# Attention layer on one core: head 0's rows loaded by chunk, one more chunk projected ahead of the heads, the rest in half-size pieces

## What was changed

Head 0's keys and queries are loaded chunk by chunk as each chunk is stored (load_first), instead of all at once after the last store; head 1's loads follow, then the stores of chunk 4, the shift row of head 0, and only then head 2's loads. Chunk 4 is projected in the prologue (EARLY = 5 chunks). Chunks 5 to 7 are projected over four heads each (heads 0 to 11 again); a projection's matmuls take 256 columns instead of 512, a value product is issued in two steps, and the norms move to key block 15. ScalarE waits for chunk 4's last store ahead of its first exponential, since the exponentials overwrite that store's source. The tile `late` is renamed `late_x`. Cut to its core:

```diff
+EARLY = BC + 1
+PARTS_LATE = 4
...
-            return 16 * loads * (g // 3 + 1)
+            first = BC if loads == LOADS_Q else BC * loads
+            return 16 * (loads * (g // 3 + 1) + (first - loads) * (g % 3 == 0))
+        def late_of(g):
+            return EARLY + g // PARTS_LATE, g % PARTS_LATE
+        def late_root_of(g):
+            c = EARLY + g // PARTS_LATE - 1
+            return c if g % PARTS_LATE == 0 and EARLY <= c < CHUNKS else None
...
+            def load_first(c):
+                for t in range(4):
+                    sp.wait_ge(s_store[t], 16 * (c + 1))
+                sp.wait_ge(s_store0[c % 2], 64 * (c // 2 + 1))
+                cols = slice(c * CT, (c + 1) * CT)
+                high, low = (k_parts[0, s, :, 0, cols] for s in range(2))
+                for half in range(2):
+                    row = half * HALF
+                    sp.dma_start(kT[0][row:row + 2 * DH, cols],
+                                 high.unsqueeze(0).broadcast_to([2, DH, CT])).then_inc(s_k[0], 16)
+                    sp.dma_start(kT[0][row + 2 * DH:row + 3 * DH, cols], low).then_inc(s_k[0], 16)
+                    sp.dma_start(kT[0][row + 3 * DH:row + SHIFT_ROW, cols], low[0:DH - 1, :]).then_inc(s_k[0], 16)
+                row = c // 2 * HALF
+                queries = q_parts[0, :, :, 0, cols].rearrange("s i t -> (s i) t")
+                sp.dma_start(qT[0][row:row + HALF, c % 2 * CT:(c % 2 + 1) * CT],
+                             queries.unsqueeze(0).broadcast_to([2, 2 * DH, CT])).then_inc(s_q[0], 16)
             for c in range(BC):
                 for t in range(4):
                     store(c, t)
                     if t == 1 and c > 0:
                         store0(c - 1)
+                if c == 1:
+                    sp.wait_ge(s_memset, N_MEMSET)
+                if c > 0:
+                    load_first(c - 1)
             store0(BC - 1)
-            batch_stored(0)
-            sp.wait_ge(s_memset, N_MEMSET)
-            for g in range(3):
-                load_head(0, g, g)
+            load_first(BC - 1)
+            load_head(0, 1, 1)
+            for t in range(4):
+                store(BC, t)
+            store0(BC)
             place_shift(0, 0)
+            load_head(0, 2, 2)
             def stored_late(g):
-                c, part = BC + g // 3, g % 3
-                if c < CHUNKS and part < 2:
-                    store(c, 2 * part)
-                    store(c, 2 * part + 1)
-                elif c < CHUNKS:
-                    store0(c)
+                c, part = late_of(g)
+                if late_root_of(g):
+                    store0(late_root_of(g))
+                if c < CHUNKS:
+                    store(c, part)
...
-            low_part0(BC - 1)
+            low_part0(EARLY - 1)
...
-                c, part = BC + g // 3, g % 3
-                if c < CHUNKS and part < 2:
-                    for t in (2 * part, 2 * part + 1):
-                        low_part(c, t, square)
-                        late_square(c, t)
-                elif c < CHUNKS:
-                    low_part0(c)
+                c, part = late_of(g)
+                if late_root_of(g):
+                    low_part0(late_root_of(g))
+                if c < CHUNKS:
+                    low_part(c, part, square)
+                    late_square(c, part)
...
+            act.wait_ge(s_store0[BC % 2], 64 * (BC // 2 + 1))
             exps(0, True)
...
-            def late_root(c, bank):
-                x, y, t = (late[:, n, :] for n in range(3))
+            def late_norms(c, bank):
                 dve.wait_ge(s_norms, c + 1)
                 dve.wait_ge(s_z1, c)
-                nc.vector.tensor_scalar(x, ps[:, bank, 0:CH], 1.0 / (SCALE * SCALE), 1.0 + EPS, ALU.mult,
+                nc.vector.tensor_scalar(late_x[:, 0, :], ps[:, bank, 0:CH], 1.0 / (SCALE * SCALE), 1.0 + EPS, ALU.mult,
                                         ALU.add).then_inc(s_root, 1)
+            def late_root(c):
+                x, y, t = (late_x[:, n, :] for n in range(3))
                 dve.wait_ge(s_root, c + 1)
                 link(nc.vector.tensor_scalar(y.bitcast(I32), x.bitcast(I32), -0.5, ROOT_GUESS, ALU.mult, ALU.add))
...
                 norm_step(c, 3)
                 if c != BC - 2:
                     to_token(c + 2)
-            scale_dim0(BC - 1)
             sum_groups(0)
+            scale_dim0(EARLY - 1)
             for pair in range(PAIRS):
...
+                c, part = late_of(g)
                 spare = 6 + (g + 1) % 2
-                late_chunk = c < CHUNKS
+                chunk = c < CHUNKS
+                if late_root_of(g):
+                    late_norms(late_root_of(g), 4)
                 if g > 0:
                     copy_out(g - 1)
                 for pair in range(PAIRS):
                     if pair == 1 and g > 0:
                         divide(g - 1)
                     max_pair(g + 1, pair)
-                if late_chunk and part == 0:
+                if chunk and part == 0:
                     late_turned(c, 0, spare)
                     late_turned(c, 1, 4).then_inc(s_vT, 1)
-                if late_chunk and part == 2:
-                    late_values(c, 1, spare)
                 set_shift(g + 1, 5)
                 if g + 2 < HEADS:
                     sum_groups(g + 2)
-                if late_chunk and part == 0:
-                    late_clip(c, 0, 5)
-                    late_clip(c, 1, 4)
-                if late_chunk and part == 1:
-                    late_clip(c, 2, 4)
-                    late_clip(c, 3, 5)
-                    late_values(c, 0, spare)
-                if late_chunk and part == 2:
-                    if c + 2 < CHUNKS:
-                        to_token(c + 2)
-                    late_root(c, 4)
+                if late_root_of(g):
+                    late_root(late_root_of(g))
+                if chunk:
+                    late_clip(c, part, spare if part else 5)
+                if chunk and part in (1, 2):
+                    late_values(c, part - 1, 4)
+                if chunk and part == 3 and c + 2 < CHUNKS:
+                    to_token(c + 2)
...
-            def late_project(c, t, k, bank):
+            def late_project(c, t, piece, bank):
+                half, k = piece // KT, piece % KT
+                cols = slice(half * CH, (half + 1) * CH)
                 w = w_sb["q" if t < 2 else "k"]
-                ins = nc.tensor.matmul(ps[0:SR, bank, :], w[:, k, (t % 2) * SR:(t % 2 + 1) * SR], vT[:, c % 2, k, :],
-                                       start=(k == 0), stop=(k == KT - 1))
-                if k == KT - 1:
+                ins = nc.tensor.matmul(ps[0:SR, bank, cols], w[:, k, (t % 2) * SR:(t % 2 + 1) * SR],
+                                       vT[:, c % 2, k, cols], start=(k == 0), stop=(k == KT - 1))
+                if piece == 2 * KT - 1:
                     ins.then_inc(s_proj, 1)
             def late_piece(g, kb):
-                c, part = BC + g // 3, g % 3
+                c, part = late_of(g)
                 spare = 6 + (g + 1) % 2
                 if c >= CHUNKS:
                     return
+                if kb == 8:
+                    after(pe, s_out, g)
+                if kb == 9:
+                    pe.wait_ge(s_gmax, (g + 2) * PAIRS)
                 if part == 0:
                     if kb == 8:
                         pe.wait_ge(s_token, c + 1)
-                        after(pe, s_out, g)
                         late_turn(c, 0, spare)
                     if kb == 9:
-                        pe.wait_ge(s_gmax, (g + 2) * PAIRS)
                         late_turn(c, 1, 4).then_inc(s_tr, 1)
                     if kb == 11:
                         pe.wait_ge(s_vT, c + 1)
                         pe.wait_ge(s_shrow, g + 2)
-                    if kb in (11, 12):
+                    if 11 <= kb < 15:
                         late_project(c, 0, kb - 11, 5)
-                    if kb in (13, 14):
-                        late_project(c, 1, kb - 13, 4)
-                if part == 1:
-                    if kb == 9:
-                        pe.wait_ge(s_gmax, (g + 2) * PAIRS)
-                    if kb in (9, 10):
-                        late_project(c, 2, kb - 9, 4)
-                    if kb == 11:
-                        pe.wait_ge(s_shrow, g + 2)
-                    if kb in (11, 12):
-                        late_project(c, 3, kb - 11, 5)
-                    if kb == 13:
-                        pe.wait_ge(s_out, g)
-                    if kb in (13, 14):
-                        ins = by_token(spare, kb - 13, vT[:, c % 2], w_sb["v"])
-                        if kb == 14:
-                            ins.then_inc(s_vps, 1)
-                if part == 2:
-                    if kb == 8:
-                        pe.wait_ge(s_out, g)
-                    if kb in (8, 9):
-                        ins = by_token(spare, kb - 6, vT[:, c % 2], w_sb["v"])
-                        if kb == 9:
```

(64 more changed lines are left out.)

## The program it belongs to

```python
v = _log_map(mu, _layernorm(x))
def proj_h(w):                                    # first dimension of a head is rebuilt from the other 15
    hh = w.reshape(B, T, h, dh)
    sp = jnp.clip(hh[..., 1:], -5.0, 5.0)
    x0 = jnp.sqrt(1.0 + jnp.sum(sp ** 2, axis=-1, keepdims=True) + EPS)
    return jnp.transpose(jnp.concatenate([x0, sp], axis=-1), (0, 2, 1, 3))
q = proj_h(v @ Wq.T); k = proj_h(v @ Wk.T); vv = (v @ Wv.T)   # by head
sc = (-jnp.einsum('bhqi,bhki->bhqk', q[..., :1], k[..., :1])
      + jnp.einsum('bhqc,bhkc->bhqk', q[..., 1:], k[..., 1:])) / dh ** 0.5
out = jnp.einsum('bhqk,bhkc->bhqc', jax.nn.softmax(sc, axis=-1), vv)
x = x + _layernorm(_project(_exp_map(mu, out @ Wo.T)))
x = x + _layernorm(_L0_ffn_ref(_layernorm(x), ...))
```

## Where the time went without the edit

| | before |
|---|---|
| median of 3 runs | 1353.38 us |
| the profiled execution | 1353.22 us, span 1351.4 us, mean granted TensorE clock 0.966 |
| TensorE matmul busy | 1188.0 us, 88% of the span |
| ScalarE busy | 1119.5 us, 83% |
| VectorE busy | 681.7 us, 50% |
| GpSimd busy | 137.7 us, 10% |
| 1,024 exponentials of 128x1024 (L550) | 974.3 us busy; idle ahead of them 108.2 us, 104.7 of it put down to the scores (L1358) |

### Its profile

One profiled execution on the slowest core, in us unless ns is written; L12 is line 12 of the kernel. 1 busy time (PEld: TensorE's weight loads), 2 busy tenths in 40 slices (PEclk: granted clock), 3 DMA queues, 4 the chain that ended last, 5 costly groups with the idle time before them and its releaser, 6 DMA issues.

```text
span 1351.4 us, 20306 instructions
## 1 busy us (share of the span) xinstructions
PE 1188.0 (88%) x7840; PEld 366.4 (27%) x7840; DVE 681.7 (50%) x1232; ACT 1119.5 (83%) x1330; POOL 137.7 (10%) x156
## 2 busy tenths in 40 slices
PE   0871699999999999999999999999999999877895
PEld 0440122222222222222222222222222223445563
DVE  5673344644544544543333344443433343598987
ACT  3470688998988988999999999999999998657572
POOL 3230011011011011000000000000000010230113
PEclk9995799999999999999999999999999999989898
DMA  5122011011011011000000100000000100000003
GB/s 181 44 65 74 13 39 39 26 39 39 26 38 39 26 39 39 26 24 24 24 24 27 33 29 28 27 24 24 25 24 26 33 13 1 1 0 1 1 16 109
DMA packets 31959, 45.02 MB, mean 33 GB/s; under 512 B 4919, under 2 KB 23735, under 8 KB 31863
## 3 DMA queue, kind: packets, MB, share of 16 engines
q1 hardware_dynamic: 31863, 43.73, 11.1%
HBM read 31.00 MB, written 12.58 MB: 32 GB/s over the span
## 4 chain that ended last, share of the span: by engine, by line
PE 39%; ACT 25%; issue 20%; DVE 13%; DMA 2%; POOL 1%; SPq 1%; ACTq 0%; DVEq 0%; POOLq 0%
ACT work L550 23%; PE ps L1371 15%; PE ps L1358 10%; PE ps L1185 3%; DVE stats L669 3%; PE ps L1258 2%; PE ps L1192 2%; PE ps L1238 2%; DVE work L1078 1%; PE ps L1379 1%; DVE v_sb L1039 1%; DVE y_sb L1039 1%; DMA q_three<-q_parts 1%; DVE v_sb L923 1%; POOL k_three L314 1%
## 5 line engine op out<-in xcount | busy, mean ns | idle before, releaser
L550 ACT ACTIVATE work<-ps 128x1024 f32<-128x1024 f32 x1024 | 974.3, 1023 | 108.2 <-PE ps L1358 104.7
L1371 PE MATMUL ps<-work,v_head 128*32 128x512 f32 x4096 | 547.3, 606 | 0.4 <-ACT work L550 0.4
L1358 PE MATMUL ps<-q_three,k_three 64*128 64x512 f16 x2048 | 397.7, 387 | 49.5 <-ACT work L550 26.6
L843 DVE TENSOR_REDUCE group_max<-ps 128x2 f32<-128x1024 f32 x256 | 312.9, 1225 | 217.1 <-PE ps L1238 217.1
L1358 PEld LDWEIGHTS ps<-q_three,k_three 64*128 64x128 f16 x2048 | 98.1, 93 | 636.8 <-ACT work L550 494.0
L932 DVE COPY oT<-ps 128x512 f32<-128x512 f32 x32 | 22.1, 691 | 196.7 <-PE ps L1371 196.7
L1238 PE MATMUL ps<-group_sums,q_three 48*128 48x512 f16 x512 | 99.7, 387 | 23.8 <-DMA q_three<-q_parts 20.3
L1371 PEld LDWEIGHTS ps<-work,v_head 128*32 128x32 f32 x4096 | 80.7, 108 | 130.9 <-issue 110.3
L342 POOL TENSOR_TENSOR v_head<-v_sb,one_col 128x256 f32<-128x256 f32 x32 | 19.6, 612 | 557.4 <-PE ps L1371 557.1
L1178 PE MATMUL ps<-ident_sb,token 128*128 128x128 f32 x160 | 23.9, 298 | 52.4 <-DVE token L767 37.5
L329 POOL TENSOR_TENSOR parts<-square,parts 120x512 f16<-120x512 f32 x16 | 18.5, 1158 | 262.4 <-DVE parts L797 262.4
(11 more groups left out here) (166 smaller groups left out, 851.4 us busy)
## 6 DMA issues: line engine op xcount, KB each, us to landing
k_three<-k_parts SPq DMA_DIRECT2D x64, 128.0 KB
q_three<-q_parts SPq DMA_DIRECT2D x64, 128.0 KB
x_sb<-in_x SPq DMA_DIRECT2D x8, 512.0 KB, 7.6
k_three<-k_parts SPq DMA_DIRECT2D x64, 64.0 KB
out<-y_sb SPq DMA_DIRECT2D x8, 512.0 KB, 2.9
q_parts<-parts SPq DMA_DIRECT2D x16, 240.0 KB, 6.8
k_parts<-parts SPq DMA_DIRECT2D x16, 240.0 KB, 6.8
k_three<-k_parts SPq DMA_DIRECT2D x64, 60.0 KB
```

Source lines behind the costliest of these rows:

```text
L550: nc.scalar.activation(probs[:, (g * KB + kb) % PROBS, :].rearrange("p (f a q) -> p f a q", f=2, a=2)[:, :, half, :], ps[:, half * 2:half ...
L843: nc.vector.tensor_reduce(group_max[:, g % 2, :, pair], ps[:, bank:bank + 2, :], AX_X, ALU.max).then_inc(s_gmax, 1)
L1358: last = nc.tensor.matmul(ps[:, half * 2 + n, :], kT[g % 3][rows, kb * P:(kb + 1) * P], qT[g % 3][rows, half * CT:(half + 1) * CT], start= ...
L1371: last = nc.tensor.matmul(ps[c * VW:(c + 1) * VW, 6 + g % 2, :], v_head[:, g % 2, kb, :], probs[:, (g * KB + kb) % PROBS, c * CT:(c + 1) * ...
```

## Measured

Faster: a run takes 1.5% less time than it did.

The changed kernel took 1331.83 us, the median of 4 runs (1331.23 to 1336.52), against 1353.44 before: a ratio of 0.985, 95% interval 0.9827 to 0.9874. Four more runs beside another set of runs before (median 1353.06) spread over 1332.33 to 1336.66, median 1335.52, ratio 0.9875 (0.9859 to 0.9891). So the change saves 17.5 to 21.6 us. The profiled execution took 1336.52 us (span 1334.7), the slowest of its four; a second trace, of a run of 1332.33 us (span 1330.5), is used beside it.

The account below looks back on a forecast made before the run. Bounds: the chain before the first exponential, where ScalarE waits, and heads 0 to 11, where TensorE sets the pace of an otherwise ScalarE-bound stream. Sum: 1353.4 - 12 (gap) - 10 (heads) = 1331 us, range 1320 to 1343.

Parts of the forecast that it names:

- The gap, forecast at 12 us gained: Wait of ScalarE before the first exponential: it would start near 133 us instead of 145.0, 12 us gained.
- the loads and the shift row would shrink: Before the first exponential: head 0's loads fall from 10.79 to about 4 us, the shift row from 9.22 to about 3.
- three heads' traffic: Before the first exponential: head 0's last query load takes 10.79 us to land because it stands behind three heads' loads.
- maxima 3.4 us sooner: Before the first exponential: head 0's group maxima expected near 119 us instead of 122.4.
- the row's landing 6.2 us shorter: Before the first exponential: the shift row, with only head 1 ahead, falls from 9.22 to about 3 us.
- chunk 4's own products and root: Before the first exponential: the maxima cannot start before these; a chunk's period is 13.0 us, with TensorE and VectorE idle there.
- The heads, forecast at 10 us gained: Heads 0 to 11: 9 us from one chunk fewer and 1 us from half-size pieces, 10 us off the time.
- One chunk fewer saves 9 us: Heads 0 to 11: projection pieces lose about 36 us, some 9 per chunk; one chunk leaves the heads.
- Half-size pieces, forecast at 1 us: Heads with pieces: smaller pieces fit each key block's slack better but add weight loads; 1 us more gained in all.
- The way to the other side: Whole kernel: chunk 4 eats the gap's gain and pieces still slow twelve heads, ending near 1356 us; no separate chance given.
- in series for its whole 13 us: Before the first exponential, in the adverse case: chunk 4 adds its full 13 us, eating the gap's gain.
- twelve heads with pieces still losing 3 us each: Heads 0 to 11, in the adverse case: the pieces' in-order waits, not their volume, cost 3 us per head.

## Afterwards

### Why the prediction was right in sum and wrong in its terms

Forecast were 1331 us, as 12 us gained ahead of the first exponential and 10 us in the heads; measured were 1331.83 us (1335.52 in a second set). That the sum came so near was luck: one term was 5.5 to 8.7 us too large and the other 3.4 to 4.2 too small, so that the errors cancel in part.

**The main cause** is the order of the transfers ahead of the first exponential. With the transfers of the change alone the kernel took 1338.74 us instead of 1353.06: 14.3 us of the 17.5 to 21.6 that the whole change saves. Of these, 10.6 us come from moving head 2's loads behind the shift row (1342.7 us with that alone): the row had landed 9.22 us after its issue behind the loads of heads 1 and 2, and with head 1's alone ahead it landed after 1.72. The rest goes, by subtraction, to loading head 0 by chunk. Moving chunk 4 into the prologue gives 12.4 us in the heads and takes 8.7 back ahead of them (first exponential at 138.15 us against 129.48): with the transfers and chunk 4 moved, but full-size pieces, the kernel took 1334.69 us. Half-size pieces give 1.3 to 2.1 us by the traces; the times do not tell them apart.

**The gap, forecast at 12 us gained**, gained 3.35 in one trace and 6.5 in the other. That the loads and the shift row would shrink was right (4.24 and 3.82 us to landing against 10.79 and 9.22), though head 0's last load did not wait for three heads' traffic: it took 10.68 us with head 2's loads moved away. The forecast's own steps, maxima 3.4 us sooner and the row's landing 6.2 us shorter, make only 9.6 of the 12; the shift row's issue, which took 2.0 us less, it did not name. The step that failed is that the maxima, from which the bound for head 0's softmax is made, would start near 119 us: they started at 125.11 and 122.20. I had counted chunk 4's own products and root, and missed that chunk 3's first-dimension rows, the last to be stored before head 0 can be loaded, now stand behind chunk 4's clips and copies in the order of three engines: their stores went out at 114.0 us in one trace and 111.4 in the other, instead of 103.7. With them put first the maxima started at 118.69; the median was 1332.08 us, against 1335.52 and 1331.83 in the two sets of the changed kernel, so the trace shows the step better than the time does. I also missed two waits at the end. The forecast had only head 1's loads ahead of the shift row, where chunk 4's stores stand too (3.60 to 3.82 us to landing, 1.72 without chunk 4). And ScalarE's table of the exponential, which used to be loaded in idle time 40 us ahead, is now loaded only when the first scores are done (at 140.35 us, 0.06 behind them; 1.28 us). It stood so in all four traces of kernels with the added wait for chunk 4's last store and no early exponential, and early in all without that wait; with an exponential put ahead of the wait it was loaded at 119.99 us. With chunk 3's rows first and both waits gone the kernel took 1328.44 us, less than any run of the changed kernel. The sum closes: in the second trace, maxima 5.8 us later than with the transfers alone, landing 1.9, table 1.3, together 9.0, and the first exponentials stand at 138.5 and 129.5.

The Trainium skill ("ScalarE: Activation LUTs", What ACT_TABLE_LOAD costs) gives 1283 ns for the load and a drain of about 1380 ns more; the trace has the 1.28 us, and from the scores' end at 140.29 to the exponential at 141.65 no room for the drain.

**The heads, forecast at 10 us gained**, gained 13.4 to 14.2. "One chunk fewer saves 9 us" was sized from ScalarE's busy time, 85.62 of 96 us against 94.81. That is no measure of work done here. ScalarE's timeline of the kernel before, first from a head without pieces, then from one with:

```profile
900.32 30.20 ACT L550 ACTIVATE work<-ps 128x1024 f32<-128x1024 f32 x32 [0.29 <-PE ps L1358]
```

```profile
172.77 1.02 ACT L550 ACTIVATE work<-ps 128x1024 f32<-128x1024 f32 x1 [0.29 <-PE ps L1358]
```

Back to back, 32 exponentials take 30.20 us, 0.94 each; one that starts after a wait is recorded at 1.02. Busy time thus overstates the work of the heads with pieces, whose exponentials wait: three heads show 92.71 us of ScalarE's busy time with pieces (182.1 to 285.2 us) and 90.31 without (865.2 to 956.7), for the same number of instructions. By the heads' own period a chunk cost 103.1 - 3 x 30.5 = 11.6 us: ScalarE's idle time grows by 9.2 us, and the other 2.4 are these longer recordings, which the forecast took for work. The Trainium skill ("ScalarE: Activation LUTs", What ACT_TABLE_LOAD costs) says that back-to-back activations overlap by about 93 ns; here it is 0.08 us.

**Half-size pieces, forecast at 1 us**: 1.3 to 2.1. TensorE had little room for a better fit: over a chunk's three heads it was idle for 2.0 us before (101.08 us busy of 103.1), over the four heads now for 1.3 (131.54 of 132.8), and a chunk costs 0.8 us less.

**The way to the other side**, near 1356 us, had chunk 4 in series for its whole 13 us and twelve heads with pieces still losing 3 us each. (Its terms, the gap's gain eaten and the heads' loss as before, come to 1353.) The first half did happen for 9.0 of the 13 us. The second did not: the twelve heads lost 46.4 us before (four chunks at 11.6) and 32.4 after (three at 10.8), and a chunk less with full-size pieces took 12.4 us with it. Whether a piece costs by TensorE's volume or by the waits that come with it, no run separates; TensorE's small idle time speaks for the volume.

### What to carry to other kernels

Work moved into a gap is priced by what stands behind it in each engine's program order, not by the idle time that the gap shows: put the last link of the old chain ahead of it. A small transfer that releases everything belongs ahead of bulk loads that nothing waits for yet. Size a stretch that one engine paces by the period of its repeats, not by another engine's busy time.

### What the runs showed of the hardware that was not expected

The same program at the same place ran eight matmuls in 5.68 us in one execution and 3.69 in another, with the granted clock at 0.55 (mostly 1.2 GHz) and 1.00 (2.4 GHz) in their stretch, both after TensorE had idled 5.2 us ahead of the transposes and norms that precede them. On the path that is 1.8 of the 4.2 us between the spans of these two executions; how the rest of the changed kernel's spread of 1331 to 1337 us comes about, no trace shows. In the kernel before, TensorE had 1.7 us on the path between chunk 3's norms and the first exponential, and its runs spread over about 1.5 us. The Trainium skill ("TensorE: Matmul & The Clock Gate", What's actually happening) says that the count of matmuls at the lower clock varies from run to run of one kernel; the two traces agree. And head 2's loads, issued behind head 0's last load, did not delay its landing: it took 10.79 us with two heads' loads following and 10.68 with one. What head 1's loads cost it is not shown.
